# Written-out chunk loops, and attention denominators from a sum kept by GpSimd

### What is the reference?

```python
def gat_conv(x, ei, W, a_src, a_dst, b, concat):
    h = (x @ W).reshape(n, H, C)
    e = leaky_relu(alpha_s[src] + alpha_d[dst], 0.2)
    m = segment_max(e, dst, num_segments=n)
    p = exp(e - m[dst])
    denom = segment_sum(p, dst, num_segments=n)
    alpha = p / (denom[dst] + 1e-16)
    out = segment_sum(h[src] * alpha[:, :, None], dst, num_segments=n)
...
x = _layernorm(x + _L0_gnn_ref(x, ...))    # 5 x segment_max of (x W + b)[src]
x = _layernorm(x + _L1_gnn_ref(x, ...))    # GAT (4 heads), GAT (4 heads), GAT (1 head)
x = _layernorm(x + _L2_gnn_ref(node_type, x, ...))
x = _layernorm(x + _L3_gnn_ref(x, ...))    # 2 x GCN
```

### What was edited?

The hardware loops (`Fori`) of the first and the gat passes become Python loops, so that each turn's instructions stand in the program on all five engines with constants for addresses and semaphore values. In the dense attention the TensorE no longer multiplies each block's weights by the picking matrix. POOL keeps a running sum of the weights of blocks 0 to 23 in two pieces of 2560 and 640 columns, and TensorE makes the denominators from that sum and from block 24 at the end. ScalarE waits for POOL before it writes a buffer of weights again. The multiplication of AGG by `has` moves from VectorE to POOL.

```diff
--- before.py
+++ after.py
@@ -238,6 +238,7 @@
         den_rows = aux[0:NDEN, 0:512]
 
         den_pick = aux[:, 512:512 + 2 * P]
+        w_sum = [aux[:, 768:768 + 2560], GS[:, 2 * NP_:2 * NP_ + NP_ - 2560]]
         nval = sb("nval", [P, NB])
         ztype = sb("ztype", [P, NB], i32)
         small = sb("small", [P, 64])
@@ -390,6 +391,7 @@
         pair_max = sem("pair_max")
         pair_w = sem("pair_w")
         pair_mm = sem("pair_mm")
+        pair_sum = sem("pair_sum")
         self_arg = sem("self_arg")
         self_exp = sem("self_exp")
         acc_sb = sem("acc_sb")
@@ -618,7 +620,7 @@
                             store_block(gat_first(k) + c - 1)
 
                 store(0)
-                with sp.Fori(1, ps["ITER"] - 1) as i:
+                for i in range(1, ps["ITER"] - 1):
                     store(i)
                 store(ps["ITER"] - 1, last=True)
             n_out = 0
@@ -775,7 +777,7 @@
                 gathers(0, first=True)
                 if k == 0:
                     list_ends()
-                with gp.Fori(1, ps["ITER"]) as i:
+                for i in range(1, ps["ITER"]):
                     gathers(i)
                 if k == 0:
 
@@ -808,6 +810,19 @@
             gp.wait_ge(item_stored, 16 * NSLOT)
             for b in range(NB):
                 gather(AGG[:, b, :], runs_cf, nodes_i[:, 0, b:b + 1], cf_in)
+            gp.wait_ge(cf_in, 16 * NB)
+            nc.gpsimd.tensor_tensor(AGG[:, :, :], AGG[:, :, :], nd(N_HAS).unsqueeze(2).to_broadcast([P, NB, D]), ALU.mult).then_inc(cf_ready, 1)
+
+
+            for m in range(NB - 1):
+                gp.wait_ge(pair_w, m + 1)
+                if m:
+                    gp.wait_ge(pair_sum, 2 * m)
+                for part, own in ((w_sum[0], soft_w[m % 3][:, 0:2560]), (w_sum[1], soft_w[m % 3][:, 2560:NP_])):
+                    if m == 0:
+                        nc.gpsimd.tensor_copy(part, own).then_inc(pair_sum, 1)
+                    else:
+                        nc.gpsimd.tensor_tensor(part, part, own, ALU.add).then_inc(pair_sum, 1)
 
         @block.scalar
         def _(act):
@@ -961,7 +976,7 @@
 
                 chunk_work(0)
                 if ps["ITER"] > 2:
-                    with act.Fori(1, ps["ITER"] - 1) as i:
+                    for i in range(1, ps["ITER"] - 1):
                         chunk_work(i)
 
                 i = ps["ITER"] - 1
@@ -1015,12 +1030,14 @@
                     act.wait_ge(pair_max, m - 1)
                 if m >= 3:
                     act.wait_ge(pair_mm, m - 2)
+                    act.wait_ge(pair_sum, 2 * (m - 2))
                 nc.scalar.activation(pos_exp[m % 2], dst_row[0], ACT.Exp, bias=hx[:, m, D:D + 1])
                 nc.scalar.activation(soft_w[m % 3], dst_row[1], ACT.Exp, bias=nodes[:, N_NEG, m:m + 1]).then_inc(pair_exp, 1)
             act.wait_ge(pair_mm, NB)
             act.wait_ge(pair_max, NB)
-            nc.scalar.copy(den_rows, PS[0:NDEN, 7, :])
             nc.scalar.copy(xT[:, :], psum_row()).then_inc(acc_sb, 1)
+            act.wait_ge(pair_mm, NB + 1)
+            nc.scalar.copy(den_rows, PS[0:NDEN, 7, :]).then_inc(acc_sb, 1)
             act.wait_ge(self_arg, 1)
             nc.scalar.activation(nd(N_SELF), nd(N_SELF), ACT.Exp).then_inc(self_exp, 1)
             norms()
@@ -1221,7 +1238,7 @@
                     nc.tensor.matmul(PS[:, 0, 0:NB * NLIST], shift[:, :], ad_flat[:, 400:400 + NB * NLIST], start=True, stop=False)
                     nc.tensor.matmul(PS[:, 0, 0:NB * NLIST], wrap[:, :], ad_flat[:, 800:800 + NB * NLIST], start=False, stop=True).then_inc(lists_ps, 1)
                     pe.wait_ge(lists_step, LISTS_TAKEN)
-                    with pe.Fori(1, ps["ITER"]) as i:
+                    for i in range(1, ps["ITER"]):
                         filters(i)
                     sort_chunk(T // CT0 - 2, SLOTS - 2)
                     sort_chunk(T // CT0 - 1, SLOTS - 1, last=True)
@@ -1237,7 +1254,7 @@
                                 item_tiles(gat_first(k) + c, range(GE), m, bank=4 + 2 * (b % 2))
 
                     chunk_items(0)
-                    with pe.Fori(1, ps["ITER"] - 1) as i:
+                    for i in range(1, ps["ITER"] - 1):
                         chunk_items(i)
                     chunk_items(ps["ITER"] - 1)
                     pe.wait_ge(item_added, NBANK * (gat_first(k) + GAT_ITEMS))
@@ -1322,15 +1339,20 @@
                 pe.wait_ge(pair_w, m + 1)
                 for c in range(0, NP_, 512):
                     n = min(512, NP_ - c)
-                    nc.tensor.matmul(PS[:, c // 512, 0:n], hx[:, m, 0:D], soft_w[m % 3][:, c:c + n],
-                                     start=(m == 0), stop=(m == NB - 1))
+                    ins = nc.tensor.matmul(PS[:, c // 512, 0:n], hx[:, m, 0:D], soft_w[m % 3][:, c:c + n],
+                                           start=(m == 0), stop=(m == NB - 1))
+                ins.then_inc(pair_mm, 1)
+            for last in range(2):
+                if last:
+                    pe.wait_ge(pair_sum, 2 * (NB - 1))
                 for j in range(NDEN):
 
                     n = min(512, NP_ - 512 * j)
-                    ins = nc.tensor.matmul(PS[:, 7, 0:n], den_pick[:, P - 1 - j:2 * P - 1 - j], soft_w[m % 3][:, 512 * j:512 * j + n],
-                                           start=(m == 0 and j == 0), stop=(m == NB - 1 and j == NDEN - 1), skip_group_check=True)
-                ins.then_inc(pair_mm, 1)
-            pe.wait_ge(acc_sb, 1)
+                    w = (w_sum[0][:, 512 * j:512 * j + n] if j < 5 else w_sum[1][:, 512 * j - 2560:512 * j - 2560 + n]) if last else soft_w[(NB - 1) % 3][:, 512 * j:512 * j + n]
+                    ins = nc.tensor.matmul(PS[:, 7, 0:n], den_pick[:, P - 1 - j:2 * P - 1 - j], w,
+                                           start=(last == 0 and j == 0), stop=(last == 1 and j == NDEN - 1), skip_group_check=True)
+            ins.then_inc(pair_mm, 1)
+            pe.wait_ge(acc_sb, 2)
             for q in range(4):
                 ins = nc.tensor.transpose(PS[:, 7, 8 * q:8 * q + NDEN], den_rows[:, q * P:(q + 1) * P], ident[0:NDEN, 0:NDEN])
             ins.then_inc(den_ps, 1)
@@ -1992,7 +2014,7 @@
                     ends_of()
                     extra = count - loop0 - per_chunk * SLOTS
 
-                with dve.Fori(1, it if kind == "first" else it - 1) as i:
+                for i in range(1, it if kind == "first" else it - 1):
                     for b in range(SLOTS):
                         chunk(i, b, False)
                         if kind == "first":
@@ -2119,8 +2141,6 @@
             vec.tensor_reduce(small[0:1, 21:22], PS[0:1, 7, 0:P], AX.X, ALU.min).then_inc(dense_step, 1)
             link(vec.memset(big_max, 0.0))
 
-            dve.wait_ge(cf_in, 16 * NB)
-            tt(AGG[:, :, :], AGG[:, :, :], has, ALU.mult).then_inc(cf_ready, 1)
             dve.wait_ge(min_ps, 2)
             link(ts(small[:, 22:23], PS[:, 7, P:P + 1], -1.0, None, ALU.add))
```

### Where does the old version spend its time?

The page is one execution under the profiler, slowest core; times in us unless marked ns, Lnnn a source line. Parts: engine busy times, 40 slices in busy tenths (PEclk is TensorE's granted clock), DMA queues, the critical chain, the costliest instruction groups (busy, mean ns, idle before and its releaser), DMA issues.

```text
span 6867.1 us, 87529 instructions
## 1 busy us (share of the span) xinstructions
PE 4123.5 (60%) x17614; PEld 2181.2 (32%) x17778; DVE 4828.5 (70%) x10805; ACT 3686.3 (54%) x5811; POOL 3915.6 (57%) x3913
## 2 busy tenths in 40 slices
PE   1287777757768987987898233333133333229798
PEld 1144445434435554554555100000000000014443
DVE  7887878777778987887888566666566666576612
ACT  0288888734444554554555377677267677415300
POOL 4367777536564664665466777777677777610000
PEclk6577777778988998998999555555555555559899
DMA  4266666658876886886888344444344444364265
GB/s 139 90 214 220 219 217 224 198 159 259 263 254 187 255 261 175 257 257 186 254 262 255 95 121 118 128 121 119 87 118 124 123 131 116 111 267 163 96 239 210
DMA packets 591578, 1252.21 MB, mean 182 GB/s; under 512 B 98658, under 2 KB 318552, under 8 KB 577682
## 3 DMA queue, kind: packets, MB, share of 16 engines
q1 hardware_dynamic: 452642, 929.31, 39.9%
q0 software_dynamic: 138480, 318.26, 18.2%
HBM read 732.89 MB, written 815.78 MB: 226 GB/s over the span
## 4 chain that ended last, share of the span: by engine, by line
PE 30%; POOL 26%; DVE 18%; issue 16%; DMA 7%; DVEq 2%; ACT 1%; SPq 1%; POOLq 0%; ACTq 0%; PEldq 0%
POOL GS L699 22%; PE PS L1128 11%; PE PS L1140 4%; DMA GS<-srt_src 4%; PE PS L1354 4%; PE PS L1156 3%; DVE GS L1939 3%; DVE X L1382 2%; PE PS L1325 2%; DVE xT L1819 2%; PE PS L1330 2%; DVE GS L1925 2%; POOL R L699 2%; PE PS L1214 1%; POOL ad_e L699 1%
## 5 line engine op out<-in xcount | busy, mean ns | idle before, releaser
L699 POOL DMA_INDIRECT GS<-table,idx x2352 | 2273.1, 966 | 932.6 <-issue 716.8
L1156 PE MATMUL PS<-X,xT 128*128 128x288 bf16 (+1 forms) x1484 | 627.4, 524 | 1374.8 <-ACT X L882 1205.7
L1128 PE MATMUL PS<-GS 128*128 128x512 fp8e4 x4992 | 1292.1, 398 | 92.0 <-issue 64.2
L1819 DVE TENSOR_TENSOR_SCAN xT<-GS,xT,PS 128x512 f32<-128x512 bf16 x828 | 1055.2, 1274 | 238.0 <-PE PS L1128 234.2
L905 ACT COPY GS<-PS 128x512 f32<-128x512 f32 x832 | 487.6, 586 | 855.6 <-PE PS L1140 817.1
L699 POOL DMA_INDIRECT R<-vrow,Hx x600 | 636.6, 1061 | 397.4 <-DMA vrow<-GS 222.5
L699 POOL DMA_INDIRECT ad_e<-vrow,Hx x600 | 652.4, 1087 | 333.2 <-issue 176.1
L891 ACT COPY GS<-GS 128x768 bf16 x832 | 691.3, 832 | 174.2 <-issue 107.5
L879 ACT ACTIVATE X<-edges,key_col 128x800 bf16<-128x800 int16 x756 | 706.7, 948 | 3.5
L1156 PEld LDWEIGHTS PS<-X,xT 128*128 128x128 bf16 x1512 | 106.8, 109 | 1894.4 <-issue 1084.9
L1140 PE MATMUL PS<-ident,xT 128*128 128x128 f32 x3328 | 570.5, 296 | 223.9 <-DVE xT L1819 223.5
(11 more groups left out here) (444 smaller groups left out, 6638.8 us busy)
## 6 DMA issues: line engine op xcount, KB each, us to landing
adj<-aggT SPq DMA_DIRECT2D x209, 1600.0 KB
vrow<-GS SPq DMA_DIRECT2D x832, 256.0 KB
GS<-adj SPq DMA_DIRECT2D x100, 1600.0 KB, 7.6
runs<-GS SPq DMA_DIRECT2D x112, 952.0 KB
GS<-srt_keep SPq DMA_DIRECT2D x208, 512.0 KB
GS<-hot_rows SPq DMA_DIRECT2D x156, 512.0 KB
runs<-GS SPq DMA_DIRECT2D x112, 448.0 KB
runs_cf<-GS SPq DMA_DIRECT2D x112, 448.0 KB
```

The costliest lines, as they stand in the source:

```text
L699: gp.indirect_dma_start(out=dst, out_offset=None, in_=src, in_offset=bass.IndirectOffsetOnAxis(ap=ix, axis=0)).then_inc(s, 16)
L1128: ins = nc.tensor.matmul(PS[:, i % 4, :], h_stage[i % 4][:, (m * SPLIT + q) * D:(m * SPLIT + q + 1) * D], hot[i % 8][:, m * GR:(m + 1) * G ...
L1156: ins = nc.tensor.matmul(PS[:, bank + j, 0:n_col], lo_hot[:, t, :], keys[t][:, 512 * j:512 * j + n_col], start=(t == 0), stop=(t == GE - 1))
L1819: vec.tensor_tensor_scan(V_sb[b], keep_row[i % 8], PS[:, b, :], V_sb[(i - 1) % 4][:, GR - 1:GR] if i else -BIG, ALU.min, ALU.max).then_inc ...
```

### What were the times without the change?

| what | value |
|---|---|
| median time | 6860.4 us |
| profiled execution, its own time | 6868.82 us |
| span of that execution | 6867.1 us |
| TensorE busy | 4123.5 us (60%) |
| VectorE busy | 4828.5 us (70%) |
| ScalarE busy | 3686.3 us (54%) |
| POOL busy | 3915.6 us (57%) |
| indirect DMAs of POOL into GS (gathers of the three passes) | 2352, mean 966 ns |

### Faster or slower?

The kernel now needs 0.85% more time.

The changed kernel took 6914.65 us (median of five runs, 6878.23 to 6931.99) against 6860.4 us before (also a median of five runs, 6843.81 to 6861.96): a ratio of 1.0085 with a 95% interval of 1.0072 to 1.0098. It is slower, and it lies above the range that was given. The profiled execution was the fastest of the five (6878.23 us, span 6876.5 us), so the trace shows some 36 us less than the median.

The account below looks back on a forecast made before the run. POOL's gathers were taken to bound the first pass, TensorE the dense attention. With exclusion 6860 - 75 - 10 + 75 = 6850 us, without it 6695; predicted 6835 us, range 6680 to 6905.

Parts of the forecast that it names:

- 75 us back from the first pass: First sparse pass: written-out loops lose POOL's wait, 65 us, and perhaps 10 us more from register work.
- 10 us from the sparse attentions: Sparse attention passes: no loop wait there; their 1568 gathers can give back 25 us at most, 10 taken.
- 75 us lost in the dense attention: Dense attention: with VectorE and POOL excluding each other (chance 0.65) the stage takes 345 us; without, 80 us less than before.
- The estimate of 13.8 us a block: Dense attention under exclusion: VectorE's two passes, 7.2 us, plus POOL's additions, 6.6 us, for each of 25 blocks.
- POOL's wait at the turn of the loop: First sparse pass: POOL waits for VectorE 2.5 us a turn; written out, at most 27 turns lose it, 65 us.
- POOL's floor of 28 gathers: First sparse pass: a turn's 28 gathers at 1.25 us each with issue, about 35.2 us against turns of 37.7.
- The strongest way to a slower kernel: Whole kernel: exclusion with little gained from the loops, because POOL's issue sets the turn; about 6900 us. Slower: chance 0.23.

### Why was the prediction wrong?

The prediction was 6835 us (6680 to 6905) and the kernel took 6914.65 us. It was a sum of three terms: 75 us back from the first pass, 10 us from the sparse attentions, and 75 us lost in the dense attention if VectorE and POOL exclude each other. That made 6850 us, given as 6835.

**The main cause of the loss is the dense attention, and its mechanism was foreseen.** With the dense attention alone changed the kernel took 6932.64 us against 6873.36 us on the same chip, a ratio of 1.0081, close to the 1.0085 of the whole change. POOL's additions (2560 and 640 columns a block) and VectorE's two passes over a block all read two tensors from SBUF, the memory in which the tiles lie, and they ran strictly one after the other: 5.46 + 3.35 + 1.40 + 3.35 = 13.56 us a block, where TensorE had needed 10.8 us with the denominators. The stage grew from 386.2 to 450.4 us. That it is exclusion, and not slow additions, is shown by the run in which VectorE's second input came from PSUM, the memory to which the matmuls write, with the maximum and the product with the counts left out: passes of 3.49 us, additions of 5.66 and 1.57 us side by side, 7.29 us a block, a stage of 301.8 us and a kernel of 6779.08 us.

The Trainium skill, "SBUF — State Buffer", section "Who interferes with whom", states that a VectorE instruction with two SBUF inputs contends with a GpSimd instruction that reads SBUF; the trace of the changed kernel (13.56 us a block) and that run (7.29 us) agree. The Trainium skill, "GPSIMD Engine Reference", section "3.1 Elementwise — side-by-side cycle accounting", gives 4497 ns for an addition of 2048 elements, by which 3200 would need an estimated 7.0 us; measured beside VectorE without exclusion were 7.2 us.

**The size of that term was slightly too large:** 75 us were forecast, 64.2 measured. The estimate of 13.8 us a block was right (13.56); it was counted for all 25 blocks, but POOL handles 24, the first by a copy, and none while the first is made. Another 10 us were gained just ahead of the stage, by the same change; the prediction had no term for them. So the change of the dense attention cost 54 us by the traces, and 59 us by the medians of the run with it alone.

**The step that failed is the first pass.** It was argued that POOL's wait at the turn of the loop, 2.5 us in 37.7, would vanish and leave POOL's floor of 28 gathers of 1.25 us, 35.2 us a turn. The wait did vanish (52.3 us became 0.9 us in 800). But the floor was taken as fixed, and it is not: in the trace of the changed kernel 28 gathers took 37.4 us, after 37.7 before, and with the loops alone written out 38.7. With the loops alone written out the kernel took 6875.82 us against 6873.36 (a ratio of 0.9991, 0.9975 to 1.0008), and in its trace 103 of 707 gathers took 1.6 to 1.8 us instead of 0.95. So of the 75 us nothing came back, and the loss of the dense attention stood alone.

VectorE takes 1.02 us a column, POOL 1.25 us a gather. A gather that started 0.74 us after a TENSOR_SCALAR, with the next one 0.28 us behind, took 0.8 us longer in 62 of 69 cases, and two periods of VectorE in all, so that the next gather often fell into the same place. In the kernel before only 2 of 728 gathers had the next TENSOR_SCALAR that close. That the pauses of the loop had kept the two trains of instructions apart is inferred from this, and not tested by itself. How many gathers are held differs between the traces, and this would also explain why the changed kernel spreads over 54 us where before spread over 18 us. That link is inferred: ten runs with the loops alone spread over 49 us, four with the dense attention alone over 18 us, and in five profiled executions the end of the pass moved by 0.74 us for each held gather.

That most of the 75 us were there to be had is shown by the run in which VectorE issued the same four instructions a column in another order: no held gather, 35.4 us for 28 gathers, the first pass 65.3 us shorter, the kernel 6790.77 us beside 6856.46 (one run of each). There VectorE's comparison was stretched from 0.33 to a mean of 0.45 us in POOL's stead. So the two engines do hold each other up in this pass as well, and the order of VectorE's instructions decides which of them pays. The Trainium skill, "SBUF — State Buffer", section "Who interferes with whom", says that a tensor_scalar can run in a mode that takes both ports and then contends with GpSimd, and that the order of issue decides who blocks. No run settles the first, since which instruction holds a gather was not found. The start times do not bear out the second as they stand: the record of the gather begins first in both orders, yet with the comparison 0.28 us behind it the gather is held, and with 0.51 us the comparison. A comparison of another form, with two SBUF inputs, left only 4 gathers over 1.6 us but 179 of 1.2 to 1.4 us among 692.

**The sparse attentions** gave what was forecast: each of the two passes was 4 to 6 us shorter in the profile (from first to last gather 993.3 us after 997.7, and 994.2 after 1000.1), about 10 us together.

**The strongest way to a slower kernel** named in the prediction, exclusion with little gained from the loops at about 6900 us, is what happened, 15 us further out. Its reason was another one: not POOL's issue, which stayed at 0.30 us, but the duration of the gathers (a mean of 1.03 us after 0.96 in this pass). The range was too narrow on that side, because the gain of the first pass was entered almost as certain in every case.

### What carries over to other kernels?

Moving elementwise work with two SBUF inputs to GpSimd, to relieve TensorE, is no gain when VectorE's own two-input passes and that work together take longer than TensorE did: here 13.56 us a block against 10.8. Add the two engines' times instead of taking the larger, unless one input of VectorE's passes can lie in PSUM (7.29 us here). When a bubble is removed from a pass that GpSimd's gathers bound, look at the gathers' durations after it and not only at their waits; a floor that is made of them can move when VectorE's train closes up. The order of VectorE's instructions inside a column is a cheap thing to try there: in one run here it was worth 66 us.

### What did the runs show of the hardware beyond that?

- An indirect gather of POOL has distinct durations in this pass: 0.95, 1.2 to 1.3 and 1.67 to 1.75 us. All 275 long ones, in the four kernels with written-out loops and the old order of VectorE's instructions, started within 0.02 us of the same place in VectorE's train, with the next TENSOR_SCALAR 0.27 to 0.29 us behind. In the new order 529 TENSOR_SCALARs began 0.51 to 0.61 us behind the start of a gather; 527 of them were themselves stretched, to between 0.43 and 0.54 us from 0.32, and no gather was long.
- VectorE's TENSOR_TENSOR of 3200 elements took 3.49 us with its second input broadcast from one PSUM column, the same as with both inputs in SBUF.
- Keeping POOL's loop as a hardware loop, with the others written out, still had POOL wait for nothing but its issue (0.30 us a gather); the wait before had come from the other engines' turn of the loop.
